# Reordered masks, evacuations and row transfers in a graph-quantile kernel, with the second bias moved into the residual

## What was changed

VectorE makes all masks of group 0 before the long list of the top class, with none left as filling, and those of group 5 before it sorts class 4, those of group 6 before class 2. ScalarE takes one mask of group 2 from VectorE, evacuates groups 3 and 4 ahead of its un-permutation masks, and has its weight matrices and those masks in another order. The second bias is no longer added on TensorE: GpSimd multiplies it by the mask and adds it to `x`. On the DMA queue the table store moves from about 12 us to behind the weights, the rows of group 5 and the place row wait for later events. The classes that GpSimd sums are the same as before (3 and 4).

```diff
-    SCALAR_HOTS = {1: 5}
+    SCALAR_HOTS = {1: 5, 2: 1}
@@ SyncE
-            sp.dma_start(b2_rows[:, :], b2.partition_broadcast(3)).then_inc(b2_in, 16)
-            sp.wait_ge(h_ready, 1)
-            sp.dma_start(table[0:N, :].rearrange("(p t) c -> p t c", t=T), h_sb[:, :, :]).then_inc(table_stored, 16)
+            sp.wait_ge(signed, T)
+            sp.dma_start(b2_rows[:, :], b2.partition_broadcast(P)).then_inc(b2_in, 16)
             for g, pieces in PLACED_ROWS.items():
                 if g == 4:
                     sp.wait_ge(own_moved, 1)
+                elif g == 5:
+                    sp.wait_ge(rows_out, LATE + 1)
...
-            sp.wait_ge(rows_out, LATE + 1)
+            sp.wait_ge(gathered_sum, 2)
             sp.dma_start(place_row[:, :],
...
             sp.dma_start(b2s[:, :], b2.rearrange("(a c) -> a c", a=1)).then_inc(weights_in, 16)
+            sp.wait_ge(h_ready, 1)
+            sp.dma_start(table[0:N, :].rearrange("(p t) c -> p t c", t=T), h_sb[:, :, :]).then_inc(table_stored, 16)
@@ GpSimd (the split of b2 in three bf16 rows is dropped)
+            pool.wait_ge(top_folded, 1)
             pool.wait_ge(b2_in, 16)
+            pool.wait_ge(mask_in, 16)
+            pool.tensor_copy(mask_f[:, :], mask8[:, :]).then_inc(b2_step, 1)
             pool.wait_ge(b2_step, 1)
+            pool.tensor_tensor(x_own[:, :, :], mask_f[:, :].unsqueeze(2).to_broadcast([P, T, C]),
+                               b2_rows[:, :].unsqueeze(1).to_broadcast([P, T, C]), ALU.mult).then_inc(b2_step, 1)
             pool.wait_ge(b2_step, 2)
+            pool.tensor_tensor(x_sb[:, :, :], x_sb[:, :, :], x_own[:, :, :], ALU.add).then_inc(b2_ready, 1)
@@ VectorE
-                fill = next_gather_hot
+                fill = None
...
-            while made["gather_hot"] < T // 2:
-                next_gather_hot()
+            gather_hot_through(0)
...
             rank_weights()
-            gather_hot_through(4)
+            gather_hot_through(5)
             sort_together([(4, 0)])
-            gather_hot_through(5)
+            gather_hot_through(6)
             read_flags()
-            gather_hot_through(6)
             sort_together([(2, 0)])
@@ ScalarE
             rows(LATE, LATE + 1)
+            scalar_gather_hot(2)
             take_own(1)
...
             rows(LATE + 1, len(ROW_BANKS))
+            act.wait_ge(weights_ready, 1)
+            take_gathered(3)
+            take_gathered(4)
             unplace_tiles(0, 1)
-            take_gathered(3)
-            unplace_tiles(1, 1)
-            take_gathered(4)
-            act.wait_ge(weights_ready, 1)
-            weight_matrices(2)
             take_gathered(5)
             act.wait_ge(weights_in, 64)
             sums_of(0)
-            unplace_tiles(2)
+            unplace_tiles(1, 1)
             hidden_of(0)
+            weight_matrices(2)
             take_part(0, 0)
+            unplace_tiles(2, 1)
+            take_part(0, 1)
             weight_matrices(1)
-            take_part(0, 1)
             take_part(0, 2)
             take_gathered(6)
             weight_matrices(5)
-            unplace_tiles(4, 1)
+            unplace_tiles(3)
             sums_of(1)
             weight_matrices(0)
             hidden_of(1)
@@ TensorE, last_layer
                 for t in range(nt):
-                    nc.tensor.matmul(y[:, r0 + t, :], ones_h[0:3, :], b2_parts[:, :], start=t == 0, stop=False,
-                                     skip_group_check=True)
                     last = nc.tensor.matmul(y[:, r0 + t, :], h1_sb[:, (r0 + t) * P:(r0 + t + 1) * P], w2s[:, :],
-                                            start=False, stop=True, skip_group_check=True)
+                                            start=t == 0, stop=True, skip_group_check=True)
```

More of the change, by code:

```diff
@@ L237, in quantile_gnn @@
         minus_ident = sb("minus_ident", [P, P], BF16)
[L238 to L241, removed]
+        b2_rows = sb("b2_rows", [P, C], FP32)
+        mask_f = sb("mask_f", [P, T], FP32)
         y_parts = sb("y_parts", [P, T, 3, C], BF16)
@@ L450, in quantile_gnn @@
         b2_ready = sem("b2_ready")
+        minus_made = sem("minus_made")
         late_keys_ready = sem("late_keys_ready")
@@ L700, in _ @@
             split(h_sb, h_parts, rest, 9).then_inc(parts_ready, 1)
-            pool.tensor_scalar(minus_ident[:, :], ident[:, :], -1.0, None, ALU.mult)
+            pool.tensor_scalar(minus_ident[:, :], ident[:, :], -1.0, None, ALU.mult).then_inc(minus_made, 1)
+            pool.wait_ge(top_folded, 1)
             pool.wait_ge(b2_in, 16)
-            pool.tensor_copy(b2_part[:, 0, :], b2_rows[:, :]).then_inc(b2_step, 1)
+            pool.wait_ge(mask_in, 16)
+            pool.tensor_copy(mask_f[:, :], mask8[:, :]).then_inc(b2_step, 1)
             pool.wait_ge(b2_step, 1)
-            pool.tensor_tensor(b2_rest[:, 0, :], b2_rows[:, :], b2_part[:, 0, :], ALU.subtract).then_inc(b2_step, 1)
+            pool.tensor_tensor(x_own[:, :, :], mask_f[:, :].unsqueeze(2).to_broadcast([P, T, C]),
+                               b2_rows[:, :].unsqueeze(1).to_broadcast([P, T, C]), ALU.mult).then_inc(b2_step, 1)
             pool.wait_ge(b2_step, 2)
[L709 to L718, removed]
+            pool.tensor_tensor(x_sb[:, :, :], x_sb[:, :, :], x_own[:, :, :], ALU.add).then_inc(b2_ready, 1)
             steps = 0
@@ L1095, in finish @@
             def finish():
+                dve.wait_ge(b2_ready, 1)
                 for half in range(2):
@@ L1365, in scalar_gather_hot @@
                 keys = keys_of(g)
-                act.wait_ge(rows_out, rows_through[g])
-                if g >= HOT_BUFFERS:
-                    act.wait_ge(gathered_sum, g - HOT_BUFFERS + 1)
+                if g in PLACED_ROWS:
+                    act.wait_ge(rows_in[g], 16 * len(PLACED_ROWS[g]))
+                else:
+                    act.wait_ge(rows_out, rows_through[g])
                 done = 3 + scalar_hots_before[g]
@@ L1694, in last_layer @@
                             pe.wait_ge(evacuated[g], 1)
-                if n == 0:
-                    pe.wait_ge(b2_ready, 1)
                 y = y_ps[n % YB]
                 for t in range(nt):
-                    nc.tensor.matmul(y[:, r0 + t, :], ones_h[0:3, :], b2_parts[:, :], start=t == 0, stop=False,
-                                     skip_group_check=True)
                     last = nc.tensor.matmul(y[:, r0 + t, :], h1_sb[:, (r0 + t) * P:(r0 + t + 1) * P], w2s[:, :],
-                                            start=False, stop=True, skip_group_check=True)
+                                            start=t == 0, stop=True, skip_group_check=True)
                 last.then_inc(y_ready, 1)
@@ L1708, in subtract_part @@
                 pe.wait_ge(y_taken[q], n + 1)
+                if (n, q) == (0, 0):
+                    pe.wait_ge(minus_made, 1)
                 for r in range(r0, r0 + nt):
@@ L1795, in late_row @@
                 broadcast_row(LATE + i)
-            gather(1, {5: lambda: late_row(0)})
+            gather(1, {1: lambda: late_row(0)})
             gather(2)
```

## What the kernel has to compute

```python
h = jnp.maximum(_layernorm(x, axis=-1), 0.0)
# inside _L0_gnn_ref, with h as its x:
adj_d = _dilate_adj(adj, mask)                  # nodes with over 10 neighbours lose some of them
agg = _weighted_nanquantile_agg(x, adj_d > 0)   # sort neighbours' values, interpolate, weigh
out = (1.0 + EPS_GIN) * x + agg
h = jax.nn.relu(jnp.einsum('bnc,ch->bnh', out, W1) + b1)
y = jnp.einsum('bnh,ho->bno', h, W2) + b2
return y * mask[..., None].astype(dtp)
# and outside: x = x + the result
```

## The kernel as it stood

| | before |
|---|---|
| median of runs | 105.45 us (104.17 to 105.82) |
| profiled execution | 106.19 us, span of its slowest core (core 2) 104.5 us |
| spans of the eight cores | 99.9 to 104.5 us |
| granted TensorE clock, mean of each core | 0.941 to 0.973 |
| busy: PE, DVE, ACT, POOL | 83.3, 75.6, 64.2, 22.2 us |
| chain that ended last | PE 59%, DMA 12%, ACT 10%, issue 5% |
| ScalarE, un-permutation mask of one tile (L1435, then L1439) | 1142 and 1150 ns |
| DMA issue to landing: place row, group 5 rows, table store | 4.7, 6.9, 7.3 us |

### Its profile

How to read it: one execution, slowest core, us unless ns; L and a number is a source line. 1 busy time by engine, 2 the same in 40 slices (tenths; PEclk the granted TensorE clock), 3 DMA queues, 4 the chain that set the end, 5 groups by cost and what they waited for, 6 DMA issues and landing times.

```text
span 104.5 us, 3842 instructions; the slowest of 8 cores (99.9 to 104.5 us)
## 1 busy us (share of the span) xinstructions
PE 83.3 (80%) x1576; PEld 68.7 (66%) x1576; DVE 75.6 (72%) x299; ACT 64.2 (61%) x154; POOL 22.2 (21%) x81
## 2 busy tenths in 40 slices
PE   0292997579999999909999659995898999999900
PEld 0160353155469999909999559975797996788900
DVE  3793197999759989997930499999993999950320
ACT  5027779429649996239089998299377884485000
POOL 7998891700000000000720067000000000000000
PEclk9999999999999999996699975999859999999996
DMA  1989999000000211114000000000000000000030
GB/s 40 228 238 311 306 323 362 5 0 0 6 0 13 62 19 40 68 60 103 0 6 6 2 1 6 6 0 0 0 6 0 0 6 0 0 3 6 0 104 16
DMA packets 3137, 6.15 MB, mean 59 GB/s; under 512 B 1004, under 2 KB 1708, under 8 KB 3116
## 3 DMA queue, kind: packets, MB, share of 16 engines
q1 hardware_dynamic: 3116, 5.86, 19.1%
HBM read 5.31 MB, written 0.54 MB: 56 GB/s over the span
## 4 chain that ended last, share of the span: by engine, by line
PE 59%; DMA 12%; ACT 10%; issue 5%; SPq 4%; DVE 4%; DVEq 0%; ACTq 0%
PE ps L1622 22%; DMA adj_in_sb<-in_adj 12%; PE ps L1572 5%; PE ps L1733 5%; PE ps L1653 4%; SPq L567 4%; PE ps L1535 4%; PE ps L1701 3%; PE ps L1551 2%; ACT off_place L1435 2%; ACT signs L1439 2%; PE ps L1682 2%; PE ps L1667 1%; PE ps L1520 1%; PE ps L1592 1%
## 5 line engine op out<-in xcount | busy, mean ns | idle before, releaser
L1622 PE MATMUL ps<-h_parts,gather_hot 128*128 128x64 bf16 x480 | 16.7, 199 | 4.6 <-issue 2.5
L1045 DVE TENSOR_TENSOR arena<-arena 128x256 f32<-128x256 f32 (+5 forms) x45 | 14.2, 338 | 8.3 <-ACT arena L1392 5.7
L1622 PEld LDWEIGHTS ps<-h_parts,gather_hot 128*128 128x128 f16 x480 | 16.1, 102 | 5.0 <-issue 4.9
L1622 PE MATMUL ps<-h_parts,adj_in_sb 128*128 128x64 bf16 x384 | 15.2, 209 | 0.0
L1622 PEld LDWEIGHTS ps<-h_parts,adj_in_sb 128*128 128x128 f16 x384 | 14.7, 109 | 0.6 <-issue 0.5
L1293 ACT ACTIVATE signs<-adj_in_sb,below 128x1024 f16<-128x1024 f32 x8 | 9.2, 1148 | 7.2 <-DMA adj_in_sb<-in_adj 7.1
L1053 DVE TENSOR_TENSOR arena<-arena 128x256 f32<-128x256 f32 (+5 forms) x42 | 13.6, 342 | 0.0
L1520 PE MATMUL ps<-eyes,ones_h 128*128 128x256 f16 x53 | 9.4, 332 | 4.7 <-POOL key_rows L639 4.7
L732 POOL TENSOR_TENSOR weighed<-arena,wgt 128x64 f32<-128x64 f32 (+1 forms) x8 | 3.2, 425 | 37.2 <-DVE wgt L1021 29.1
L1520 PEld LDWEIGHTS ps<-eyes,ones_h 128*128 128x128 f16 x53 | 5.9, 120 | 7.2 <-POOL key_rows L639 4.7
L1396 ACT ACTIVATE arena<-ps,kept 128x64 f32<-128x64 f32 x25 | 5.7, 318 | 7.6 <-PE ps L1622 7.0
(11 more groups left out here) (223 smaller groups left out, 157.2 us busy)
## 6 DMA issues: line engine op xcount, KB each, us to landing
adj_in_sb<-in_adj SPq DMA_DIRECT2D x8, 512.0 KB, 10.2
x_sb<-in_x SPq DMA_DIRECT2D x1, 256.0 KB, 2.9
table<-h_sb SPq DMA_DIRECT2D x1, 256.0 KB, 7.3
place_row<-turned_rows SPq DMA_DIRECT2D x1, 256.0 KB, 4.7
out<-yb SPq DMA_DIRECT2D x2, 128.0 KB, 2.8
placed_rows<-turned_rows SPq DMA_DIRECT2D x1, 192.0 KB, 6.9
placed_rows<-turned_rows SPq DMA_DIRECT2D x1, 160.0 KB, 4.2
placed_rows<-turned_rows SPq DMA_DIRECT2D x1, 128.0 KB, 5.7
```

What stands on the lines that cost most here:

```text
L1045: firsts.append(larger and note(nc.vector.tensor_tensor(exchange_at(k, m, c, larger), exchange_at(k, m, c, first), exchange_at(k, m, c, se ...
L1622: last = nc.tensor.matmul(gathered_ps[bank_of[g]][:, j, :], hot[:, t, j * P:(j + 1) * P], h_parts[:, t, part, :], start=(t, j, part) == (0 ...
```

## On the chip

Change in run time: -4.8%.

The kernel after the change took 100.12 us (median of four runs, 99.33 to 101.02) beside 105.63 us for the kernel before; the ratio is 0.9524 with a 95% interval of 0.9406 to 0.9642. It is faster by 5.0 us by the ratio, 5.5 by the two medians, where the prediction had expected 3.2 to 3.8. Some executions of every kernel fall in a slower state of the chip, and each ratio here is estimated without them, so it isn't exactly the quotient of the two medians beside it.

What follows compares the result with a forecast made beforehand. TensorE bounds the kernel from 31 us: 2.1 + 1.5 + 1.6 + 1.5 = 6.7 us, plus 0.4 for bias matmuls. As ScalarE then sets the pace, 3.2 to 3.8 us remain: 101.8 us expected, range 99.6 to 104.3.

Steps and rivals of the forecast that it cites:

- the bias matmuls: In the last layer on TensorE: taking three of them away gives 0.4 us, and the tail gets 0.3 us shorter.
- The masks' stop: TensorE's 2.13 us wait for group 5's masks goes, and 1.5 us of slow matmuls behind it.
- The stop for batch 0's hidden layer: TensorE's 1.59 us stop there and the slow 63 matmuls behind it (3.46 against 2.01 us) go.
- ScalarE then sets the pace: After group 6's gather, ScalarE's queue limits the gain; TensorE gets a new stop of some 2 us before the second subtraction.
- Group 6's evacuation at about 76 us and batch 1's hidden layer at about 84: ScalarE's queue counted forward from 63 us: evacuation about 76 instead of 79.61 us, hidden layer about 84 instead of 86.94.
- lie off the path: GpSimd's work on x and VectorE's unfilled top list were said not to affect the time.
- The danger it named: Group 5's rows land several microseconds late, or traffic lengthens TensorE's 2.5 us stop: 107 us; chance of slower 0.06.

## Looking back

### Why the prediction held in its total and missed in its parts

The forecast was 101.8 us with a range of 99.6 to 104.3; 100.12 us was measured, a gain of 5.0 us by the ratio (0.9524) where 3.2 to 3.8 had been summed. That the time lies in the range is in part luck: one of the two gains that the sum was built on, 3.1 us from ScalarE's order, did not exist at the end, and the bias matmuls gave 2.0 us where 0.7 had been put. The measured gain has two main causes, each of about 2%:

1. The bias matmuls. With the second bias alone taken off TensorE the ratio was 0.9793. This is the term of the sum that was mis-sized. The prediction took each bias matmul for its own 0.13 us and came to 0.4 us for three tiles and 0.3 us in the tail, where five tiles are left, 0.65 us even at its own price. The two fp32 matmuls behind each were slower as well: a tile of the last layer goes from 0.49 to 0.24 us, on all eight tiles, which are on TensorE's busy path: 2.0 us. The run with the bias alone paid back up to 0.9 us of it early on, where TensorE waited 0.88 us for masks that VectorE made late, and the full change doesn't.
2. The stop for group 5's masks. VectorE idled 5.73 us and then made the masks while TensorE waited 2.13 us. With VectorE's mask order alone changed the stop was gone and the ratio was 0.984. With that and the moved transfers it was 0.9788.

The steps of the prediction, one by one:

- The masks' stop, 2.1 us and 1.5 us of slow matmuls behind it: the stop and the slow matmuls behind it (5.91 us, then 4.37) did go, but this was no net gain of 3.6 us. Done alone it gave 1.6%, as TensorE then waited 1.5 us for GpSimd's sum. The prediction named two cures together; it takes one. In the full change, with VectorE's old order put back, the time was 100.32 us (ratio 0.9494), the cores' median end of TensorE 1.0 us later, and the stop at most 0.5 us, most likely since the packed group's early evacuation does the same work.
- The stop for batch 0's hidden layer, 1.6 us and 1.5 us behind it, as ScalarE makes one un-permutation mask there and not two: this step failed as a gain from ScalarE's order. With ScalarE's old order put back in the full change the time was 99.04 us (ratio 0.9484), no slower. The 1.6 us stop is 1.1 us there, as it already is with the mask order alone. On the slowest cores the stretch from the start of group 4's gather to the end of group 6's did shrink as summed, from 23.3 to 15.8 us beside a forecast of 7.1 us less. But what ScalarE's new order gives there it takes again behind it: with the new order TensorE's last layer of batch 0 starts 2.4 us earlier than with the old one and that of batch 1 0.8 us later (medians of the cores).
- That ScalarE then sets the pace, and TensorE gets a new stop of some 2 us before the second subtraction: right, 2.18 us on the slowest core, 2.0 to 2.2 on the others. What it missed is the price: on the slowest core the clock then fell, and two rows of ten fp32 matmuls took 2.34 us each instead of 1.26. From there to the end of the class sums it needed 7.4 us, where core 0, at the full clock, needed 4.5. Core 0 then waited 1.7 us for ScalarE, which the slowest core did not, so about 1.2 us of the price were left.
- Group 6's evacuation at about 76 us and batch 1's hidden layer at about 84: 73.55 and 82.23 us. Most of the difference lies ahead of them. The slowest core began group 4's gather at 52.96 us, the slowest one before at 55.19, and the prediction took the part before that as unchanged. TensorE's stop without a releaser ahead of group 4 was 2.5 us before on the slowest core and 1.2 us after.
- That GpSimd's product and sum on x and VectorE's list of the top class, now without masks as filling, lie off the path: nearly. GpSimd's work made two small VectorE operations 1.2 us longer together, of which 0.25 us reached TensorE. That it was so little is owed to group 0's masks being made ahead of the list: with the bias moved alone, and half of these masks still made behind the slowed operations, TensorE waited 0.88 us.
- The danger it named, that group 5's rows land late, did not come: they landed after 4.4 us instead of 6.9, and VectorE made group 5's masks without a pause. The moved transfers alone gave a ratio of 0.9972, which is no measurable difference.

What is open: 0.9788 for mask order with transfers and 0.9793 for the bias multiply to 0.9585, and the kernel with all but ScalarE's order measured 0.9484. The last 1% would belong to the earlier key row, to the masks of group 0 made in one go and to the one mask given to ScalarE. None of them was run alone, and the intervals (0.5 to 0.7% each side) hardly part it from nothing. For the masks of group 0 the traces give a size: 0.88 us of waiting with the bias alone, 0.25 us in the full change, so 0.6 us. TensorE's stops without a releaser fell from a median of 1.86 to 0.73 us. They were 1.42 us with the transfers as before and only the bias moved, so it isn't shown what shortens them, and up to 1.1 us of the gain may be theirs.

### What to carry to other kernels

Put a price on a tiny matmul by the time from one tile's start to the next, with and without it, and not by its own step: here its own step was 0.13 us and the tile's difference 0.25. Before summing the stops that a reordering removes, follow each in-order engine to its next wait. Two stops that hang on the same late producer are one gain, and a queue that is as long as before only hands its wait to another place. When one change holds two cures of one stop, expect the second to be worth little, and undo each alone to see whether one of them costs something.

### What the runs showed of the hardware

**fp32 matmuls behind a bf16 one.** In the kernel before a pair of fp32 matmuls (128x64, full clock) that followed a bf16 matmul of three rows took 0.36 us until the next started; in a row of six such fp32 matmuls a pair took 0.24 to 0.27 us. Why the pair is slower behind the bf16 matmul is not shown.

**VectorE held up by GpSimd.** GpSimd's product and sum over 128x512 fp32 and the VectorE operations beside them, in the kernel after (timeline of POOL, then of DVE):

```profile
31.09 1.04 POOL L711 TENSOR_TENSOR x_own<-mask_f,b_rows 128x512 f32<-128x512 f32 x1
32.21 1.27 POOL L714 TENSOR_TENSOR x_sb<-x_sb,x_own 128x512 f32<-128x512 f32 x1
```

```profile
31.73 0.43 DVE L901 CAST top_int<-top_words 128x8 int32<-128x8 f32 x1
32.07 0.41 DVE L905 MAX8 top_int<-fold_rest 128x8 int32<-128x256 f32 x1
32.41 1.10 DVE L905 TENSOR_SCALAR mask_steps<-skip_step,srec 128x3 f32<-128x3 f32 x1
```

The cast took 0.16 us in the kernel before and the operation on three columns 0.21 us. Here they take 0.43 and 1.10 us, and each ends as GpSimd's does (32.16 and 32.13 us, 33.51 and 33.48 us), while the search for the maximum between them, over 256 columns, kept its length (0.43 us before). The Trainium skill, "GPSIMD Engine Reference", section Specifications, says that GpSimd's SBUF interfaces are shared with VectorE, with contention for VectorE's instructions in a 2-port perf mode or with two SBUF inputs; the trace agrees that some are held and others not.

**A stop at a fixed instruction.** The timeline of PE on core 0 of the kernel before:

```profile
46.34 0.20 PE L1622 MATMUL ps<-h_parts,gather_hot 128*128 128x64 bf16 x1 [0.99 <-issue]
46.38 3.84 PE L1622 MATMUL ps<-h_parts,adj_in_sb 128*128 128x64 bf16 x126
51.17 0.69 PE L1622 MATMUL ps<-h_parts,adj_in_sb 128*128 128x64 bf16 x18 [0.95 <-issue]
```

The first stop stands before the last matmul of group 1 on every core of the kernel before, 0.43 to 2.47 us long, whatever the time at which TensorE gets there. The second, where there is one, comes 127 matmuls later, which with a weight load each are 254 instructions. The Trainium skill, "Runtime: NRT & Kernel Launch", section Instruction fetch mechanics, says that an engine's instruction memory is refilled in blocks of 16 KiB, 256 instructions, by DMA, at a cost that is mostly hidden. The spacing is close to that; the cost was not hidden here, and on the slowest core the low clock behind it made 144 matmuls take 5.91 us, where cores with a stop under 1 us needed 4.65. No run here took the block boundary away, so the cause itself is not shown.

**The clock after a stop.** A stop of about 2 us was followed by a low granted clock on some cores and not on others: after the 2.0 to 2.2 us stop before the second subtraction the slowest core had two slices at 0.5 and was granted 0.50 of the full clock from 72 us to 76 us, core 6 had 0.59 there, and the other six cores the full clock behind the same stop.
